# Decayed attention: the scores ahead of the transposes in the two diagonal steps of each chunk

## The edit

In the steps 0 and 1 of each chunk TensorE issues the scores of the unit two ahead before the transposes, and not behind them. In all other steps the order stays. Nothing is added or removed, and no wait changes.

```diff
             for k in range(UNITS + LAG + BEHIND):
                 if k == LAG:
                     pe.wait_ge(z.constants, V_SAVED)
+                diagonal = 0 <= k - LAG < UNITS and (k - LAG) % QB < 2
+                if diagonal and k + AHEAD < UNITS:
+                    scores(k + AHEAD)
                 if 0 <= k - LAG < UNITS:
                     weights(k - LAG)
-                if k + AHEAD < UNITS:
+                if not diagonal and k + AHEAD < UNITS:
                     scores(k + AHEAD)
```

## The program it belongs to

```python
q = (x @ Wq.T + bq).reshape(B, T, H, hd)      # B, T, D = 2, 1024, 128; H = 16 heads, hd = 8
k = (x @ Wk.T + bk).reshape(B, T, H, hd)
v = (x @ Wv.T + bv).reshape(B, T, H, hd)
scores = jnp.einsum('bqhd,bkhd->bhqk', q, k) * scale
decay = jnp.exp(-alpha * jnp.abs(idx[:, None] - idx[None, :]))
attn = jax.nn.softmax(scores * decay, axis=-1)
out = jnp.einsum('bhqk,bkhd->bqhd', attn, v).reshape(B, T, D)
return out @ Wo.T + bo
```

## The kernel as it stood

| what | value |
|---|---|
| time, median of 3 | 551.93 us (551.48 to 570.59) |
| the profiled execution's own time | 555.25 us |
| its span on the slowest core | 553.3 us |
| spans of the eight cores | 543.7 to 553.3 us |
| TensorE busy | 483.2 us, 87% |
| VectorE busy | 419.6 us, 76% |
| ScalarE busy | 374.7 us, 68% |
| GpSimd busy | 233.2 us, 42% |

### Profiler output for the unedited kernel

One profiled execution on the slowest core, in us unless ns is written; L12 is line 12 of the kernel. 1 busy time (PEld: TensorE's weight loads), 2 busy tenths in 40 slices (PEclk: granted clock), 3 DMA queues, 4 the chain that ended last, 5 costly groups with the idle time before them and its releaser, 6 DMA issues. The chain is left out here.

```text
span 553.3 us, 10518 instructions; the slowest of 8 cores (543.7 to 553.3 us)
## 1 busy us (share of the span) xinstructions
PE 483.2 (87%) x3655; PEld 311.3 (56%) x3655; DVE 419.6 (76%) x907; ACT 374.7 (68%) x693; POOL 233.2 (42%) x355
## 2 busy tenths in 40 slices
PE   3918999999999999767899899899788888887897
PEld 2703344434444444455788575676646777776786
DVE  4699998899999985287787629677799799984432
ACT  4762888888888889755532656685376789965532
POOL 4268687667766674440000000025003788843200
PEclk9855999999999999989999999999999799999887
DMA  5056734644410003000000000000530000000000
GB/s 149 23 156 197 237 114 121 211 121 123 123 42 2 1 3 115 1 0 2 0 1 0 2 1 1 1 1 1 219 132 0 2 0 2 2 1 0 1 0 9
DMA packets 9732, 29.29 MB, mean 53 GB/s; under 512 B 2512, under 2 KB 3536, under 8 KB 9296
## 3 DMA queue, kind: packets, MB, share of 16 engines
q1 hardware_dynamic: 7948, 26.20, 15.6%
q10 hardware_dynamic: 1348, 1.90, 1.1%
q0 software_dynamic: 384, 0.53, 0.4%
HBM read 23.38 MB, written 5.24 MB: 52 GB/s over the span
## 5 line engine op out<-in xcount | busy, mean ns | idle before, releaser
L1181 DVE CUSTOM_DVE_ANT_0 attention_arena<-bank,attention_arena 128x1024 f32<-128x1024 f32 x128 | 150.2, 1221 | 12.7 <-PE bank L1039 10.6
L1201 ACT ACTIVATE attention_arena<-bank 128x512 f32<-128x512 f32 x256 | 138.6, 592 | 21.9 <-PE bank L1052 15.8
L970 POOL TENSOR_TENSOR attention_arena<-attention_arena 128x256 f32<-128x256 f32 x128 | 76.5, 613 | 41.5 <-DVE attention_arena L1181 40.0
L1113 PE MATMUL bank<-attention_arena 128*32 128x256 f32 x1024 | 81.6, 391 | 0.7 <-ACT attention_arena L1201 0.2
L115 PE MATMUL bank<-ident 128*128 128x128 f32 x520 | 68.6, 284 | 0.1
L2018 POOL TENSOR_TENSOR scaled_low<-ffn_tile,scaled_high 128x512 fp32r<-128x512 f32 x8 | 10.3, 1293 | 135.9 <-ACT scaled_high L2082 135.9
L115 PEld LDWEIGHTS bank<-ident 128*128 128x128 f32 x520 | 65.3, 200 | 3.1 <-issue 2.1
L2536 POOL TENSOR_TENSOR mixer_arena<-mixer_arena 128x1536 f32<-128x1536 f32 x15 | 51.6, 3449 | 6.8 <-ACT mixer_arena L2464 6.8
L1113 PEld LDWEIGHTS bank<-attention_arena 128*32 128x32 f32 x1024 | 20.3, 108 | 38.4 <-ACT attention_arena L1201 28.1
L1088 PE MATMUL bank<-attention_arena 51*128 51x256 bf16 x384 | 37.7, 274 | 1.7 <-ACT attention_arena L1201 1.1
L1039 PE MATMUL bank<-attention_arena 64*128 64x512 bf16 x128 | 27.1, 421 | 13.2 <-DMA attention_arena<-k_parts 8.7
(11 more groups left out here) (407 smaller groups left out, 1009.9 us busy)
## 6 DMA issues: line engine op xcount, KB each, us to landing
late<-exp_w SPq DMA_DIRECT2D x1, 4694.5 KB, 15.6
ffn_tile<-ffn_w SPq DMA_DIRECT2D x2, 1536.0 KB, 8.3
attention_arena<-q_parts SPq DMA_DIRECT2D x16, 96.0 KB
ffn_tile<-q_parts SPq DMA_DIRECT2D x16, 96.0 KB
attention_arena<-before_folded SPq DMA_DIRECT2D x8, 144.0 KB
attention_arena<-q_folded SPq DMA_DIRECT2D x7, 144.0 KB
attention_arena<-after_folded SPq DMA_DIRECT2D x7, 144.0 KB
att_tile<-att_w SPq DMA_DIRECT2D x1, 908.0 KB, 7.5
```

The source lines that it names most:

```text
L970: nc.gpsimd.tensor_tensor(own(k), own(k), t.rowmax[:, k % 32:k % 32 + 1].broadcast_to([P, 2 * P]), ALU.subtract).then_inc(z.lowered, 1)
L1113: mm = nc.tensor.matmul(pv[32 * h:32 * (h + 1), :], t.vstat[g % 2][:, j, h, :], t.probsT[:, b % PROBS, h // 2, h % 2, :], start=(s == 0), ...
L1181: nc.vector.tensor_tensor_reduce(weighted(k), score[k % 2][:, :], t.decay[:, start:start + T], 1.0, NEG, ALU.mult, ALU.max, t.rowmax[:, k ...
L1201: nc.scalar.activation(t.probsT[:, b % PROBS, e].rearrange("p q t -> p (q t)"), tiles[tile_of(b, e) % 3], ACT.Exp).then_inc(z.emptied, 1)
```

## Expected

The prediction had TensorE, VectorE and ScalarE keeping step in the attention loop, with no saving on TensorE and ScalarE delayed. It summed 8 x 0.38 + 8 x 0.17 = 4.4 us, about 4 us, to 556 us, range 550 to 562 us.

## Measured

The kernel needs nearly the same time, 0.49% more.

The kernel after takes 554.43 us (median), against 551.86 us for the kernel before in the same comparison: 1.0049 times the time of before, with a 95% interval of 1.0031 to 1.0066. That is 2.6 us more; 556 us was forecast. A median in this text is over every execution of a kernel, and ratios and intervals leave out the slow ones, such as one of 570.59 us before and one of 589.84 us after. The profiled execution took 554.56 us and its slowest core's span is 552.4 us.

The account below looks back on a forecast made before the run.

Parts of the forecast that it names:

- TensorE's work does not shrink: Two diagonal steps: TensorE issues matmuls without a hole for 4.03 us, none of that work goes away, so no saving.
- VectorE's saved 0.63 us per chunk can't be banked: VectorE's idle 0.63 us before its reduce goes, but two steps later it must copy lines that TensorE makes later.
- ScalarE pays, in the chunks with two line copies: ScalarE already waits for TensorE before transposed tile and lines; scores ahead add the full 0.38 us in half of 16 chunks.
- The two delays don't add up: ScalarE's diagonal steps: the scores ahead add 0.38 us only once per chunk, since the second delay replaces the first.
- The cross products already wait for ScalarE: After the diagonal steps: ScalarE runs back to back, twelve exponentials in 6.93 us, and the next cross products wait for it.
- In these chunks 0.38 us was taken: Chunks with both line copies, half of the 16: the scores' full 0.38 us is added, 8 x 0.38 us.
- In the other eight chunks 0.17 us was taken: Other chunks: ScalarE still has 0.21 us idle before its save, which leaves 0.17 us of delay, 8 x 0.17 us.

## Afterwards

### Why the prediction was right, and where its sizes were off

The time rose by 2.6 us (ratio 1.0049, interval 1.0031 to 1.0066), where about 4 us had been forecast, and the mechanism that was named is the one that the runs show. Lines are here the rows of maxima that TensorE transposes in the second of the two diagonal steps of a chunk; VectorE copies them out of PSUM once, and ScalarE once or, in half of the 16 chunks, twice. The measured numbers by point:

- **TensorE's work does not shrink.** Right. From its first matmul in the two diagonal steps to the cross products behind them TensorE took 4.03 us before, in a chunk with two line copies (107.05 to 111.08 us), and 4.01 us after in a chunk with one (101.09 to 105.10 us). In a chunk with two it was 4.35 us after (111.92 to 116.27 us), of which 0.28 us are a wait for ScalarE.
- **VectorE's saved 0.63 us per chunk can't be banked.** Right, and shown, but for a detail: the copy of the lines was put two steps later, and in the trace it is the next thing that VectorE does after the reduce that starts earlier. VectorE is idle there again: 14.5 us in all against 4.9 us before. That wait is harmless in itself: with the scores ahead in the first diagonal step alone it was 9.0 us and the time was that of before (ratio 1.0006, 0.9990 to 1.0022); with them ahead in the second alone it was 4.9 us and the whole loss was there (ratio 1.0042, 1.0015 to 1.0069). With ScalarE's second copy made by GpSimd, taking VectorE's copy out of the last eight chunks gave it 1.3 us per chunk, and the chunk periods did not move. The Trainium skill, page "PSUM — Partial Sum Buffer", section "Engine vs sequencer instructions", says that the queues of VectorE, ScalarE and GpSimd are strictly first in, first out and that TensorE's matmuls keep program order; the trace agrees: the reduce at 115.31 us had its scores since 114.22 us (113.83 + 0.39) and stood behind the line copy.
- **ScalarE pays, in the chunks with two line copies.** Right, and this is the main cause of the measured outcome. With the scores ahead, the transposed lines reach ScalarE 0.32 us later. From its first line copy, through the two exponentials and the save, to the products with the values that wait for the save, a chunk with two copies took 2.33 us before (109.40 to 111.73 us) and 2.34 us after (114.58 to 116.92 us): there was no slack, so the 0.32 us went into the chunk's period (the time from one save to the next), from 10.95 and 11.00 us to 11.27 and 11.32 us. Eight such chunks make 2.6 us. With ScalarE's second copy made by GpSimd and all else as changed, these periods were 10.83 and 10.90 us and the time 552.29 us (ratio 1.0016, 0.9989 to 1.0043), the same periods as when that copy was moved in the kernel before. So the order of TensorE's work costs 0.32 us per chunk with ScalarE's second copy and nothing without it.
- **The two delays don't add up.** Right. With the scores ahead in the first diagonal step alone ScalarE waited 0.62 us before the first exponential and 0.19 us before the lines, in place of 0.29 and 0.51 us, and no period grew.
- **The cross products already wait for ScalarE.** This reading was wrong. What showed it was a weight load of TensorE that was idle for 0.41 us while TensorE's matmuls went on without a hole, and the same 0.41 us stands in a chunk where ScalarE had slack. The matmuls of the cross products waited only after the change, 0.28 us. What ScalarE held up before, by about 0.1 us per chunk with two copies, is the products with the values, which wait for its save: with the second copy on GpSimd in the kernel before, the periods of these chunks fell from 10.95 and 11.00 us to 10.83 and 10.90 us.
- **In these chunks 0.38 us was taken; it measured 0.32 us.** The duration of the scores' matmuls (0.38 us) was used, where the step from their start to the start of what follows counts: 108.07 to 108.39 us in the kernel before, 113.83 to 114.15 us in the kernel after.
- **In the other eight chunks 0.17 us was taken; it measured nothing.** This is the term that was mis-sized. The forecast set ScalarE's idle time before the save, 0.21 us, against the whole delay. In such a chunk line copy to products took 2.24 us before (131.40 to 133.64 us) and 1.92 us after (103.76 to 105.68 us), and 1.92 us again (177.45 to 179.37 us) when three of TensorE's eight transposes were left out and the cross products and the products waited for ScalarE. The slack was 0.32 us: the shown 0.21 us and about 0.1 us more, since an activation that isn't kept waiting starts before the one ahead ends (two exponentials of 0.593 us each took 1.09 us together). The Trainium skill, page "ScalarE: Activation LUTs", says in its section "What ACT_TABLE_LOAD costs" that back-to-back ACTIVATEs overlap by about 93 ns; the trace agrees, 2 x 0.593 - 1.09 = 0.10 us.

The products that end these stretches in the timeline of the kernel before, core 5, first in the chunk with two line copies and then in the one with one copy:

```profile
111.73 0.64 PE L1113 MATMUL bank<-attention_arena 128*32 128x256 f32 x8
...
133.64 0.64 PE L1113 MATMUL bank<-attention_arena 128*32 128x256 f32 x8
```

With both sizes put right the sum is 8 x 0.32 = 2.6 us. In the trace of one core fourteen periods grew from 151.98 to 154.45 us, and 2.24 us of these 2.47 us are these steps; 0.22 us more lie in one late period (10.88 to 11.10 us) whose cause wasn't found. It is long on all cores of the two kernels that have the scores ahead in the second step and both line copies on ScalarE, and 10.90 us where the second copy is on GpSimd.

What the runs do not settle: with the second copy on GpSimd the medians with and without the change were 552.29 and 550.50 us, though the loop's periods agree within 0.03 us, one early period aside that differs from core to core. Of twelve executions each, five with the change and one without it had cores that were longer than the others by some 4 us or more; the medians of the rest are 551.17 and 550.50 us, so 0.7 us is open. With the scores ahead in the first diagonal step alone the median core of an execution took 548.0 us on average against 547.4 us for the kernel before, which neither the slowest core's time nor the loop's periods show. And which engine sets the stretch before the lines was not isolated.

### What to carry to other kernels

Before reordering one engine's work to feed a neighbour sooner, follow what the other neighbour loses: here VectorE got its scores one set of transposes sooner and could use none of it, and ScalarE, with no slack in half of the chunks, passed the delay on in full. Measure slack as the time between two fixed events with and without pressure (2.24 against 1.92 us), not from the idle time shown between two instructions, which leaves out what would overlap. An engine's idle time that moves from one instruction to another is no evidence of a cost: a wait of 13.8 us in all cost nothing, while one of 0.28 us in half of the chunks, behind the engine in need, went with the loss.

### What the runs showed of the hardware that was not expected

Two exponentials of 128x512 that follow each other in the diagonal steps start about 0.5 us apart (1.09 us for two of 0.593 us). In the plain steps twelve of them take 6.79 us with no idle time shown, 0.56 us apart. The difference, 0.06 us per instruction, is not shown as idle time, so a row without idle time is no proof that ScalarE is full; what holds it there was not tried.
